# Weight halves, a bias split and a decay table prepared ahead of the first block loop

## What was changed

The three weight loads and the decay table's load go up in the queue, to the place behind the small loads. ScalarE makes the high halves behind the rows of the decay mask, VectorE the low halves and the bias' parts behind the first four shared tiles; both places are ahead of the first block loop.

```diff
@@ SyncE
             sp.dma_start(qkb[:], qk_b).then_inc(s_small, 16)
             sp.dma_start(vb[:], v_b.partition_broadcast(P)).then_inc(s_small, 16)
             sp.dma_start(ob[:], o_b.partition_broadcast(P)).then_inc(s_small, 16)
+            for j, w in enumerate((q_w, k_w, v_w)):
+                sp.dma_start(wa_raw[j][:], w).then_inc(s_was[j], 16)
+            sp.dma_start(dec[:], masks[:, 0:SEQ]).then_inc(s_dcy, 16)
 ...
                 for b in range(XRING):
                     load(b)
-                if f == 0:
-                    for j, w in enumerate((q_w, k_w, v_w)):
-                        sp.dma_start(wa_raw[j][:], w).then_inc(s_was[j], 16)
-                    sp.dma_start(dec[:], masks[:, 0:SEQ]).then_inc(s_dcy, 16)
@@ ScalarE, ffn(f), behind shared(0, AHEAD[f], f * NJ)
                     act.activation(rows_q[0:8, :], place_q[:], ACT.Copy).then_inc(s_row, 1)
+                    for j in range(3):
+                        act.wait_ge(s_was[j], 16)
+                        act.activation(wa[j][0][:], wa_raw[j][:], ACT.Copy, scale=1.0 if j else HD ** -0.5)\
+                            .then_inc(s_wah, 1)
 ...
                 if AHEAD[f] < NT:
                     shared(AHEAD[f], NT, j0 + NB)
-                if f == 0:
-
-                    for j in range(3):
-                        act.wait_ge(s_was[j], 16)
-                        act.activation(wa[j][0][:], wa_raw[j][:], ACT.Copy, scale=1.0 if j else HD ** -0.5)\
-                            .then_inc(s_wah, 1)
@@ VectorE, ffn(f)
                 shared(0, AHEAD[f], f * NJ)
                 j0 = f * NJ + AHEAD[f]
+                if f == 0:
+                    for j in range(3):
+                        dve.wait_ge(s_wah, j + 1)
+                        dve.scalar_tensor_tensor(out=wa[j][1][:], in0=wa_raw[j][:], scalar=1.0 if j else HD ** -0.5,
+                                                 in1=wa[j][0][:].bitcast(F32), op0=ALU.mult, op1=ALU.subtract)\
+                            .then_inc(s_wap, 1)
+                    bias_rows()
 ...
                 dve.wait_ge(s_ysh, NT * (f + 1))
-                if f == 0:
-                    for j in range(3):
-                        dve.wait_ge(s_wah, j + 1)
-                        dve.scalar_tensor_tensor(out=wa[j][1][:], in0=wa_raw[j][:], scalar=1.0 if j else HD ** -0.5,
-                                                 in1=wa[j][0][:].bitcast(F32), op0=ALU.mult, op1=ALU.subtract)\
-                            .then_inc(s_wap, 1)
-                    bias_rows()
```

## The program it belongs to

```
x = x + 0.5 * ffn(layernorm(x))
x = x + attn(layernorm(x))
x = x + 0.5 * ffn(layernorm(x))

ffn(x):   probs = softmax(x @ Wr.T + bias); w, idx = top_k(probs, 2); w = w / (sum(w) + 1e-9)
          routed = sum over the two experts e of  w_e * ((silu(x @ Wg[e]) * (x @ Wu[e])) @ Wd[e])
          shared = (silu(x @ sWg) * (x @ sWu)) @ sWd
attn(x):  Q, K, V = x @ w.T + b, in 16 heads;  S = K Q^T / 4, masked causally, minus the distance i - j
          softmax(S) @ V;  @ o_w.T + o_b
```

## Where the time went without the edit

| | before |
|---|---|
| median of 3 runs | 350.5 us (347.91 to 351.94) |
| the profiled execution, its time / its span | 349.44 us / 347.6 us |
| busy: TensorE / VectorE / ScalarE / GpSimd | 256.7 / 246.8 / 179.2 / 156.7 us |
| mean granted TensorE clock | 0.879 of full speed |
| first block loop, first to last transposed block | about 54.5 to 97 us |

### Profiler output for the unedited kernel

How to read it: one execution, slowest core, us unless ns; L and a number is a source line. 1 busy time by engine, 2 the same in 40 slices (tenths; PEclk the granted TensorE clock), 3 DMA queues, 4 the chain that set the end, 5 groups by cost and what they waited for, 6 DMA issues and landing times.

```text
span 347.6 us, 6600 instructions
## 1 busy us (share of the span) xinstructions
PE 256.7 (74%) x1816; PEld 185.4 (53%) x1819; DVE 246.8 (71%) x826; ACT 179.2 (52%) x497; POOL 156.7 (45%) x252
## 2 busy tenths in 40 slices
PE   1835309999995388888999999988467289999900
PEld 1534106999983256544333333456267169999700
DVE  5777964888868972657899998447577218888716
ACT  3796204777644156456666767773432027777400
POOL 7307860667762003302767754320037604677620
PEclk9958558999999589998999999999859759999955
DMA  6982228745207007992542300000002254553037
GB/s 223 390 316 93 77 76 237 218 137 176 74 2 223 19 10 212 240 263 88 125 91 93 93 2 5 1 2 0 0 33 106 102 157 132 153 156 111 18 113 249
DMA packets 30522, 41.87 MB, mean 120 GB/s; under 512 B 5893, under 2 KB 24077, under 8 KB 30488
## 3 DMA queue, kind: packets, MB, share of 16 engines
q1 hardware_dynamic: 24824, 29.89, 28.2%
q0 software_dynamic: 5664, 11.57, 10.8%
HBM read 27.98 MB, written 16.53 MB: 128 GB/s over the span
## 4 chain that ended last, share of the span: by engine, by line
PE 52%; DVE 15%; POOL 11%; DMA 8%; issue 6%; ACT 6%; SPq 1%; another core or an unknown queue 1%; POOLq 0%; DVEq 0%; ACTq 0%
PE bank L326 23%; POOL slots_x L577 9%; PE bank L1120 6%; PE bank L1083 5%; PE bank L1013 4%; PE bank L1096 3%; DVE bank L1539 3%; PE bank L333 3%; PE bank L923 2%; PE bank L908 2%; DVE res L1483 2%; DMA yg<-results 2%; PE bank L901 2%; DMA slots_x<-xn,slot 1%; DVE stats L1281 1%
## 5 line engine op out<-in xcount | busy, mean ns | idle before, releaser
L588 POOL DMA_INDIRECT results<-ysb,where x62 | 60.7, 979 | 48.9 <-ACT where L745 25.9
L1539 DVE CUSTOM_DVE_ANT_0 bank<-bank,dec 128x512 f32<-128x512 f32 (+3 forms) x128 | 60.1, 518 | 12.5 <-PE bank L1083 11.5
L872 ACT ACTIVATE ct<-bank 128x512 f32<-128x512 f32 (+1 forms) x96 | 44.7, 521 | 17.5 <-PE bank L1096 16.8
L577 POOL DMA_INDIRECT slots_x<-xn,slot x32 | 35.1, 1097 | 32.6 <-DVE slot L1349 23.6
L741 ACT ACTIVATE xT_h<-bank 128x256 fp32r<-128x256 f32 x62 | 23.8, 384 | 43.2 <-PE bank L1013 35.2
L634 POOL TENSOR_SCALAR_AFFINE_SELECT ct<-ct 128x256 f32<-128x256 f32 x64 | 24.7, 407 | 39.4 <-ACT ct L872 39.2
L326 PE MATMUL bank<-wh,xT_h 128*128 x124 | 41.1, 332 | 1.2 <-DVE xT_l L1436 1.2
L1436 DVE TENSOR_TENSOR xT_l<-bank,xT_h 128x256 fp32r<-128x256 f32 x62 | 26.3, 425 | 18.3 <-ACT xT_h L741 18.2
L1399 DVE TENSOR_TENSOR hm<-sg,bank 128x128 f32<-128x128 f32 x78 | 22.4, 287 | 23.1 <-ACT sg L687 22.0
L1083 PE MATMUL bank<-stk_q,stk_k 96*128 96x512 bf16 (+3 forms) x128 | 34.3, 310 | 2.3 <-DMA stk_q<-parts_d 0.6
L326 PE MATMUL bank<-wh,xT_l 128*128 x124 | 35.6, 287 | 0.0
(11 more groups left out here) (208 smaller groups left out, 692.8 us busy)
## 6 DMA issues: line engine op xcount, KB each, us to landing
xp<-slots_x SPq DMA_DIRECT2D x62, 128.5 KB
w_raw<-in_experts SPq DMA_DIRECT2D x17, 384.0 KB, 7.7
yg<-results SPq DMA_DIRECT2D x16, 256.0 KB, 5.3
parts_d<-part SPq DMA_DIRECT2D x6, 384.0 KB, 5.1
stk_k<-parts_d SPq DMA_DIRECT2D x8, 192.0 KB, 3.6
stk_q<-parts_d POOLq DMA_DIRECT2D x8, 192.0 KB, 4.4
res<-in_x SPq DMA_DIRECT2D x4, 256.0 KB, 3.2
stk_k<-parts_d SPq DMA_DIRECT2D x8, 128.0 KB, 4.0
```

The costliest lines, as they stand in the source:

```text
L577: pool.indirect_dma_start(slots_x, to, xn[:, t, :], None)\
L588: pool.indirect_dma_start(results, to, ysb[c % RING][:], None, bounds_check=4 * N - 1, oob_is_err=False).then_inc(s_ys[c % RING], 16)
L872: act.activation(ct[n % 6][:, a:b], bank[2 + i][:, 0:b - a], ACT.Exp).then_inc(s_exp, 1)
L1539: dve.tensor_tensor_reduce(s_i, s_i, dec[:, SEQ - w:SEQ], 1.0, NEG, ALU.add, ALU.max, mmax[g % 2][:, n % G * QT + i:n % G * QT + i + 1])\
```

## Measured

New time over old: 0.9919, so faster.

Over 19 runs of each kernel the median is 346.85 us with the change (345.09 to 350.4) and 349.76 us before (347.44 to 352.68; the 350.5 us at the head of this document was the median of the first three). The ratio is 0.9919, 95% interval 0.9893 to 0.9945: 2.8 us faster (1.9 to 3.7 us). The ratio leaves out the slow runs, among them two of 350.4 us with the change. The profiled execution took 346.15 us, its span is 344.4 us, its mean granted clock 0.879 as before.

The account below looks back on a forecast made before the run. VectorE was taken to bound the kernel at the end of the first feed-forward stage; 3.9 us gained less 0.6 for the stretched scatter, some 3.3 us, gave 347.2 us, range 344.8 to 350.2.

Parts of the forecast that it names:

- VectorE's queue sets the end of the first stage: End of first feed-forward stage: VectorE bounds the kernel; its low halves and bias steps hold the next stage's rows 4.62 us.
- The gathered rows leave 3.9 of the 4.6 us to be gained: End of first feed-forward stage: additions also need gathered results from DRAM; first pair done near 110.7 instead of 114.61 us.
- The moved work fits into VectorE's idle time before the first block: Ahead of the first block loop: VectorE waits 6.52 us before its block at 55.55 us, and 4.6 us fit there.
- the overrun of that window: Strongest opposing case: loads or stretched scatters hold the moved work, 4.6 us stand before the first block; slower given 0.07.
- The 354.5 us given for that case: Time if the moved work overruns its idle window: 3.9 us given back, plus the stretched scatter and a colder TensorE.
- GpSimd's last scatter of rows, stretched by VectorE's work beside it: Ahead of the block loop, which starts when that scatter lands: 0.96 us with VectorE idle; charged 0.4 to 0.8 us.
- The 1.77 us that the forecast took as a measure: Ahead of the block loop: length of a GpSimd scatter beside VectorE's splits, against 0.96 us with VectorE idle.
- Taking the loads out of the block loop gives nothing: Block loop: removing the loads gains nothing, since TensorE sets its pace.
- The landing of the gathered rows, carried over from another stage, as one fixed figure: End of first stage: second tile lands 3.81 us after first issue, as in the second feed-forward stage, at about 109.5 us.

## Looking back

### Why the prediction came out as it did

The change made the kernel 2.8 us faster (ratio 0.9919, 0.9893 to 0.9945); forecast were 3.3 us and 347.2 us, measured is 346.85 us. The main cause is that ten instructions of VectorE, 4.6 us long (three low halves of the attention weights and seven small steps on the V bias), no longer stand between the last shared tile and the additions of the gathered results. With the weight loads and ScalarE's high halves moved but VectorE's work left in place, the kernel took 350.1 us, ratio 1.0004 (0.9975 to 1.0033): the rest of the change alone gains nothing measurable. With nothing moved but the seven bias steps, 2.8 us of VectorE's work, it took 347.23 us, ratio 0.9925 (0.9900 to 0.9950): within the intervals as much as the whole change gains. The changed kernel was traced in two executions, and some of what follows differs between them.

Point by point:

- *VectorE's queue sets the end of the first stage.* Right, by those two runs.
- *The gathered rows leave 3.9 of the 4.6 us to be gained, with the first pair of row tiles done 5.0 us behind the first gathering load.* Right. It was 4.85 us in both traces of the changed kernel. In the second, which agrees with the trace of before within 0.02 us at the gathering's issue, the pair is done at 110.51 us instead of 114.61 us: 4.1 us.
- *The moved work fits into VectorE's idle time before the first block.* Right. It ends 2.1 us ahead of it, and still 1.2 us ahead when it is held back until the last scatter of rows is issued, in a trace whose first block came 0.9 us late; so the overrun of that window, by which the kernel would have become slower, did not occur. The 354.5 us given for that case does not come out of its terms: 4.6 less 3.9 us and 0.8 us for the scatter make 352.0 us, and the rest is put down to a colder TensorE without a row. Where TensorE was colder in the first trace of the changed kernel, its loop took 1.7 us longer.
- *GpSimd's last scatter of rows, stretched by VectorE's work beside it, costs 0.4 to 0.8 us.* This term was mis-sized. The scatter takes 1.17 us beside the low halves, and 0.96 us when they come behind it or the bias steps come first: 0.2 us. The 1.77 us that the forecast took as a measure belongs to a scatter beside four splits of 128x768; the scatter of 1.17 us stands beside the smaller low halves of 128x512. The Trainium skill ("SBUF — State Buffer", Who interferes with whom) says that a VectorE instruction with two SBUF inputs contends with a GpSimd instruction that reads SBUF; the low halves and the splits are such instructions, and the traces agree, with 1.17 us beside the one kind and up to 1.77 us beside the other against 0.96 us with neither. A small step of the bias with two inputs (3x256) beside the scatter took 0.49 us where it takes 0.41 us otherwise, and left the scatter at 0.96 us.
- *Taking the loads out of the block loop gives nothing.* Right. From TensorE's first work to the last result scatter the loop took 51.50 us before and 51.35 us with the loads and high halves moved.
- *The landing of the gathered rows, carried over from another stage, as one fixed figure.* Here a step was missing. With VectorE's work gone, the gathering is what VectorE waits for, and when it starts varies. It was issued 2.2 us behind the last result scatter's issue in the trace of before, but 3.73 us in one trace of the changed kernel and 2.21 us in the other. Before, such a delay would have been hidden: in the second trace of the changed kernel the second tile's rows were there at 109.24 us, and in the trace of before VectorE came to them only at about 113.4 us (an estimate, one addition of 0.41 us behind 112.96 us). Now VectorE waits for them: 1.72 us for the first tile in the first trace, 0.22 us in the second.

The terms as the second trace has them, 4.1 us less some 0.2 us, make 3.9 us, and that trace's span is 3.8 us shorter than before. The runs gave 2.8 us, so about 1 us is missing. Two accounts would fill it, and the cause stays open. One is the variable landing: in the four traces with all of VectorE's work moved (two of the changed kernel, one with that work held back behind the last scatter, one with the bias steps first) the gathering was late by 0, 1.5, 1.95 and 0.5 us, 1.0 us on the mean. The other is TensorE's clock at the start of the block loop: in the same four traces the loop took 51.5, 53.2, 54.0 and 51.3 us where it took 51.5 us before, again 1.0 us more on the mean, and the two long ones had a granted clock of 0.50 until past 59 us. Both together would leave 1.9 us, the lower end of the interval. The mean granted clock does not speak for the second: it was 0.881 over the 19 runs of the change and 0.879 over 20 runs of the kernel before. Neither was tested by itself, and single executions of the changed kernel spread from 345.09 to 350.4 us. The forecast's 3.3 us thus came close to the runs in part by luck: a scatter charged too dear made up for some of what the terms left out.

The first trace alone would mislead. Its block loop takes 53.2 us instead of 51.5 us, with the granted clock at 0.50 of 2.4 GHz, 1.2 GHz, until past 59 us (11 matrix products from 57 to 59 us where the second trace has 18), and its results land late; the second trace of the same kernel has neither. At the first pair the first trace is only 1.5 us ahead of the trace of before (113.12 and 114.61 us), though its span is 3.2 us shorter: the rest arose later in the execution, so a single span does not measure this change.

### What to carry to other kernels

Work that a stage's last wait does not need, but that stands ahead of it in the queue of the engine that waits, is worth moving to that engine's idle time; here that gained 2.8 us of 349.76 us. Its value is its length less what the next wait keeps, read from a place where that wait already ends last. Once the work is gone, VectorE's wait for the transfer behind it, formerly hidden, is paid for, 1.72 us in one execution and 0.22 us in another, so the gain is to be expected as the mean over landings and not as that of one trace. Before a difference of 1 or 2 us between two traces is explained, a second trace of the same kernel shows whether it belongs to the change at all.

### What the runs showed of the hardware

Eight executions were traced: one of the kernel before, two of the changed kernel and five of its variants. The delay from the issue of the last result scatter (first stage) to the issue of the gathering that waits for it was 2.2 us in five of them and 2.69, 3.73 and 4.16 us in three. A load of instructions, one packet of 16 KB, appears in every one of the eight near there. Movement in 40 slices of 0.1 us from 104.5 us in the first trace of the changed kernel, whose last scatter is issued at 104.54 us and should land by 106.75 us:

```profile
GB/s 0 0 0 3 3 0 0 0 0 0 0 0 0 164 0 0 3 2 0 0 0 0 0 0 0 0 0 0 0 0 0 0 0 0 0 0 0 0 0 0
q8 instruction: 1, 0.02, 1.8%
```

The packet starts at 105.8 us, between issue and landing, and the gathering is issued 2.45 us behind it. In the second trace of that kernel, in slices from 100.5 us, it starts at 101.7 us, ahead of the last scatter at 103.45 us, which is not delayed:

```profile
GB/s 0 0 0 0 0 0 1 4 1 0 0 0 164 0 0 0 0 0 0 2 3 1 0 0 0 0 0 0 0 0 0 0 2 3 0 0 0 0 0 0
q8 instruction: 1, 0.02, 1.6%
```

In all three late traces the packet starts between issue and landing (0.3, 1.3 and 2.0 us behind the issue), and the gathering follows it by 2.2 to 2.5 us. In the other five it starts ahead of the issue or within 0.1 us of the gathering's. The recorded packets of the last scatter itself are not late: in the first trace of the changed kernel they come at 106.1 to 106.3 us (the 3 and the 2 behind the 164), 1.6 to 1.8 us behind the issue as in the trace of before; the gathering follows them by 2.0 us there and by 0.5 us before. That an instruction load holds up what comes between them and the gathering fits all eight traces, but nothing was run to make it happen, and the three late ones are all of kernels with the whole of VectorE's work moved. The Trainium skill ("DMA: Bandwidth & Descriptors", Anatomy of one DMA) puts a transfer issued from GpSimd's queue at about 2.0 us plus its bytes over 436 GB/s, by its figures an estimate of 2.3 us for the 131 KB of one scatter; the five undisturbed traces agree with 2.2 us, the other three do not.
